# Attention over edges in chunks of 128 slots, and node phases with four PSUM banks

## The chip, the cores and the metric

The kernel runs on one core of a Trainium2 chip. The metric is the time of one execution on the device in microseconds (us). The engines are PE (TensorE), DVE (VectorE), ACT (ScalarE), POOL (GpSimd) and SP (SyncE); POOL's indirect DMAs gather table rows by a list of indices, one row for each of 128 partitions.

## The reference

A graph of 3125 nodes with 128 features and 50000 edges, sorted by destination, goes through four blocks, each with a layer norm and relu ahead and a residual behind:

```python
x = x + transformer_conv(transformer_conv(h))   # 2 layers, 8 heads, softmax over the edges of a destination
x = x + gat(gat(h))                             # 2 layers, 1 head, with self loops
x = x + edge_attention(h)                       # below
x = x + knowledge_graph(h)                      # rows of 474 relations, three softmax sums, three products
```

The change is in the third block, whose softmax runs over the edges of a *source*:

```python
q_e, k_e, v_e = q[src], k[tgt], v[tgt]
e = exp(clip(sum(q_e * k_e, -1) * SCALE, -10, 10))
out = segment_sum(e[..., None] * v_e, src) / (segment_sum(e, src)[..., None] + 1e-8)
out = out.reshape(n, 128) @ W_out.T
```

## The kernel before, in words

Nodes lie in 25 groups of 128 (`NTL`). The kernel alternates node phases, in which all nodes are normalised and projected into a table in DRAM, with stages over the edges. Five row layers (0 and 1 conv, 2 and 3 gat, 4 knowledge graph) work on 123 tiles in 31 batches of 4 (`BT`); in each, POOL gathers table rows (L807), DVE scores and weighs them, PE expands and sums by one-hot matrices, and SP writes the sums to DRAM and reads them back. After its layer's last gather POOL fetches 72 tiles of relation rows for layer 4 (`relations_ahead`, L816) into the same store, and SP writes them to DRAM (L617). POOL may start the next layer when the node phase's table has landed (`tabled_all`). Every engine's order is written out by hand; semaphores tie them.

**The query stage** (third block) lies between node phases 4 and 5. It works on edges sorted by source, so its keys (source x 4096 + destination) are sorted during layer 0 (L1720), counted per node group in layer 1 and placed in layer 2 (L1752 to L1774): a chunk is 512 slots (`SLOTS`) that all belong to one group of 128 sources, `GID` names the group of each and `OFFI` its first key. There are 122 chunks, the most that can be needed (`QB`, L31); a slot past its group's edges falls out of the one-hot, and slots past the last edge hold a padding key, whose destination is clipped to the last node (L1797). In layer 3 SP reads 122 offsets into a register and issues 122 DMAs of 512 keys (L672 to L680). After layer 3 PE turns them (L1317) and DVE splits them into `QDST` and `NLS` (L1792). A chunk is a batch n of 4 tiles:

- POOL gathers 4 x 128 rows of keys and values (L843 to L850), up to six batches ahead.
- PE turns the one-hots (L1329), loads the group into a register (L1333) and expands the queries of that group by four matmuls (L1339), two batches ahead; `q_sums` (L1344) adds four products into one PSUM bank.
- DVE multiplies, reduces, weighs (L1967, L1969, L1978), and `q_added` (L1983) loads the group into a register and adds the bank into that group's sums `QACC`.

**Node phases.** DVE runs `front(p, c)` for each chunk c of four groups (normalise, residual, layer norm), PE turns them (L1095), ACT copies the turned chunk to SBUF (L889), PE projects tile by tile into two PSUM banks in turn (L1110, waiting at L1103 until the tile two before was read), and DVE (phases 0, 1, 4, 5; `back`, L1455) or ACT (2, 3; `copied`) reads them. The orders:

```python
for i in range(last + 1):        # PE, L1160
    node_transposed(p, i)
    if i: node_projected(p, i - 1)
node_projected(p, last)
for c in range(NG):              # DVE, L1478
    front(p, c)
    if c and p in (0, 1, 4): back(p, c - 1)
```

Of the kernel before, what the change touches and what calls it, by code (L numbers as in the profile page):

```python
# [29 lines left out]
SHIFT = SLOTS.bit_length() - 1  # L30
QB = (E + NTL * (SLOTS - 1)) // SLOTS  # L31
# [37 lines left out]
def build(nc, a, out):  # L69
# [24 lines left out]
    with ExitStack() as ctx:  # L94
# [69 lines left out]
        GIDF = sb("GIDF", [P, QB])  # L164
        GID = sb("GID", [P, QB], i32)
        OFFF = sb("OFFF", [P, QB])
        OFFT = sb("OFFT", [P, QB])
        OFFI = sb("OFFI", [P, QB], i32)
        QKEY = sb("QKEY", [P, QB, BT], i32)
        QSRC = sb("QSRC", [P, QB, BT], i32)  # L170
        QDST = sb("QDST", [P, QB, BT], i32)
        NLS = sb("NLS", [P, QB * BT])
# [142 lines left out]

        psum = [ctx.enter_context(nc.psum_tensor(f"bank{n}", [P, 512], f32)) for n in range(8)]
# [8 lines left out]
        ps_pj = psum[4:6]  # L325
# [167 lines left out]
        def _(sp):  # L493
# [139 lines left out]
            def row_layer(l, p):  # L633
# [14 lines left out]
                for b in range(NB):  # L648
# [9 lines left out]
                    if l == 3:  # L658
                        keys_of_batches(b)
# [11 lines left out]

            def keys_of_batches(b):  # L672
                if b == 0:
                    sp.wait_ge(s_off, 1)
                    sp.wait_ge(s_sortedw, 16)
                for n in range(4 * b, min(4 * b + 4, QB)):
                    sp.load([regs[0]], OFFI[0:1, n:n + 1])
                    first = sp.snap(regs[0], min_val=0, max_val=P * NSORT - SLOTS)
                    sp.dma_start(SX[1 - in_order][n:n + 1, :],
                                 sorted_keys[bass.ds(first, SLOTS)].rearrange("(a c) -> a c", a=1)).then_inc(s_kb, 16)  # L680
# [51 lines left out]
        def _(pool):  # L732
# [100 lines left out]
            for l in range(4):  # L833
                tabled_all(l)
                for b in range(NB):
                    gather(l, b)
                relations_ahead(l)
# [5 lines left out]
            for n in range(QB):  # L843
                if n >= 6:
                    pool.wait_ge(Q["wt"], n - 5)
                for t in range(BT):
                    nc.gpsimd.indirect_dma_start(  # L847
                        out=q_edges(n)[:, t, :], out_offset=None, in_=table_q[:, :],
                        in_offset=bass.IndirectOffsetOnAxis(ap=QDST[:, n, t:t + 1], axis=0)
# [8 lines left out]
        def _(act):  # L858
# [32 lines left out]
            def copied(p, c):  # L891
                width = D + 2
                for t in G4[c]:
                    act.wait_ge(s_pj, projected(p, t))
                    if c >= 2:
# [3 lines left out]
                                         ps_pj[(JBASE[p] + t) % 2][:, 0:width], ACT.Copy).then_inc(s_pjr, 1)  # L899
# [167 lines left out]
            def tanh(t):  # L1067
# [4 lines left out]
                nc.scalar.activation(staged(c % 2, 384)[:, t % 4, :], ps_pj[(JBASE[6] + t) % 2][:, 0:3 * P],  # L1072
# [9 lines left out]
        def _(pe):  # L1082
# [15 lines left out]
            def node_projected(p, i):  # L1098
                j, group = HBASE[p] + i, blocks(p)[i]
                pe.wait_ge(s_ht, j + 1)  # L1100
                for n, (t, m) in enumerate(group):
                    if m == 0 and projected(p, t) > 2:
                        pe.wait_ge(s_pjr, projected(p, t) - 2)  # L1103
                    o_ = ps_pj[(JBASE[p] + t) % 2]
# [55 lines left out]
            def node_phase(p):  # L1160
                last = len(blocks(p)) - 1
                for i in range(last + 1):
                    node_transposed(p, i)
                    if i:
                        node_projected(p, i - 1)
                node_projected(p, last)

            def row_layer(l):
# [26 lines left out]
                def maxima_transposed(b):  # L1195
# [3 lines left out]
                    if l == 0 and 0 <= b - 1 - TURN0 < N_TURNS:  # L1199
                        pe.wait_ge(s_turned, b - TURN0)  # L1200
                    for i in range(len(tiles_of(b))):
# [63 lines left out]
                for b in range(NB):  # L1265
# [14 lines left out]
                    if l == 0 and 0 <= b - TURN0 < N_TURNS:  # L1280
# [6 lines left out]
                        last.then_inc(s_turnps, 1)  # L1287
                    if l == 0 and 1 <= b and b + AHEAD_OF - 1 < NB:
# [28 lines left out]
            pe.wait_ge(s_kb, 16 * QB)  # L1317
            for q in range(BT):
                last = nc.tensor.transpose(psum[2][:, q * P:(q + 1) * P], SX[1 - in_order][:, q * P:(q + 1) * P],
                                           ident[:])  # L1320
            last.then_inc(s_kbps, 1)
# [10 lines left out]
            def q_expansion(n):  # L1332
                pe.load(regs, GID[0:1, n:n + 1])  # L1333
                g = pe.snap(regs[0], min_val=0, max_val=NTL - 1)
# [3 lines left out]
                for t in range(BT):  # L1338
                    last = nc.tensor.matmul(ps_qe[n % 2][:, t * P:(t + 1) * P], OHT[:, n % 2, t, :],  # L1339
# [4 lines left out]
            def q_sums(n):  # L1344
                pe.wait_ge(Q["wt"], n + 1)
                if n >= 2:
                    pe.wait_ge(Q["acc"], n - 1)
# [696 lines left out]
```

## Time and profile before

| | |
|---|---|
| median of three runs | 4720.67 us (4719.67 to 4720.73) |
| the profiled execution | 4721.9 us, its span 4720.1 us |
| layers 0 and 1, with phases 1 and 2 behind them | 195 to 908, 908 to 1627 us |
| layers 2 and 3, with phase 3 between them | 1627 to 2242, 2331 to 2990 us |
| phase 4, query stage | 2990 to 3088, 3088 to 3727 us |
| phase 5 and relation rows, layer 4, phase 6 | 3727 to 3820, 3820 to 4675, 4675 to 4720 us |

In the page and in every view times are us from the start of the span. A row of the timeline has start, length, engine, line, instruction, what it writes and reads, how many were merged, and in brackets the idle time of its engine ahead of it with what ended that. The chain of waits goes back from the last instruction to what released each step; its share by engine is of the span. "issue" is time in which an engine waits for nothing that the profile shows.

### The profile page before, as it was taken

The page shows a single profiled execution, that of the slowest core. Times are in us where ns is not written, and L with a number is a line of the kernel's source. Part 1 is how long each engine was busy: PE and PEld are TensorE (multiplying, and loading weights), DVE is VectorE, ACT ScalarE, POOL GpSimd, SP SyncE. Part 2 cuts the span into 40 slices and gives each one's busy share as a digit, 9 for nine tenths or more (in the row PEclk, how much of TensorE's full clock was granted, in tenths as well). Part 3 has the DMA queues.
Part 4 walks back from the last instruction along what each step waited for, and adds up shares of the span by engine and source line. Part 5 has one row for each costly group of instructions (what it writes and reads, how often), then busy time and mean ns, then how long its engine had stood idle before and what let it go on. Part 6 is the DMA issues. An engine that isn't in the chain of part 4 may idle for free.

```text
span 4720.1 us, 54274 instructions
## 1 busy us (share of the span) xinstructions
PE 2952.9 (63%) x15235; PEld 2275.0 (48%) x15235; DVE 2351.9 (50%) x3691; ACT 1376.4 (29%) x4249; POOL 3331.3 (71%) x3510
## 2 busy tenths in 40 slices
PE   1476775456666456665456666466666428888887
PEld 0255554234444344554344444255655416666666
DVE  5587775355555533333222223544444436676764
ACT  0223231112221211111111111045454225555554
POOL 4477777677777677777777777567777677777770
PEclk7677676777676566666666665578888659999998
DMA  3355555544445433334533335343334664444453
GB/s 111 110 146 146 146 148 118 171 130 135 135 134 119 129 67 69 69 69 64 132 67 70 70 70 64 94 123 105 105 106 102 84 118 123 128 121 128 124 117 84
DMA packets 451856, 513.70 MB, mean 109 GB/s; under 512 B 131373, under 2 KB 351755, under 8 KB 451554
## 3 DMA queue, kind: packets, MB, share of 16 engines
q0 software_dynamic: 136032, 328.32, 32.0%
q1 hardware_dynamic: 315522, 181.88, 13.2%
q8 instruction: 126, 2.06, 0.2%
q14 instruction: 176, 1.44, 0.1%
HBM read 406.26 MB, written 103.59 MB: 108 GB/s over the span
## 4 chain that ended last, share of the span: by engine, by line
POOL 51%; issue 19%; DVE 14%; PE 11%; DMA 3%; SPq 1%; ACT 1%; DVEq 0%; POOLq 0%; ACTq 0%
POOL R L807 39%; POOL R L847 9%; PE bank L1230 3%; POOL R L828 2%; PE bank L1110 2%; DVE Z L1832 1%; DVE SCR L1830 1%; DVE SCR L1845 1%; PE bank L1235 1%; PE bank L1232 1%; DVE Z L1828 1%; DMA R<-table,IDX 1%; DMA R<-table_q,QDST 1%; PE bank L1239 1%; PE bank L1244 1%
## 5 line engine op out<-in xcount | busy, mean ns | idle before, releaser
L807 POOL DMA_INDIRECT R<-table,IDX x2460 | 2330.9, 948 | 831.2 <-issue 746.0
L1239 PE MATMUL bank<-R,OH 128*128 128x136 f32 (+1 forms) x3936 | 942.2, 412 | 164.2 <-DVE R L1916 84.2
L1239 PEld LDWEIGHTS bank<-R,OH 128*128 128x128 f32 x3936 | 809.9, 300 | 316.3 <-DVE R L1916 107.4
L936 ACT ACTIVATE OS<-bank 128x136 f32<-128x136 f32 (+2 forms) x615 | 199.4, 324 | 2147.0 <-PE bank L1248 1197.3
L1202 PE MATMUL bank<-ident,RMB 128*128 128x128 f32 x615 | 155.0, 399 | 842.8 <-DVE RMB L1858 842.8
L847 POOL DMA_INDIRECT R<-table_q,QDST x488 | 464.9, 953 | 197.6 <-issue 146.5
L1202 PEld LDWEIGHTS bank<-ident,RMB 128*128 128x128 f32 x615 | 98.8, 198 | 865.2 <-DVE RMB L1858 865.1
L1823 DVE TENSOR_TENSOR SCR<-bank,R 128x16 f32<-128x16 f32 (+1 forms) x62 | 11.5, 186 | 735.0 <-DMA R<-table,IDX 735.0
L1230 PE MATMUL bank<-R,OH 128*128 128x259 f32 x984 | 323.7, 412 | 0.0
L1890 DVE TENSOR_TENSOR SU<-SCR,bank 128x128 f32<-128x128 f32 (+4 forms) x155 | 35.5, 229 | 577.0 <-PE bank L1208 570.5
L1349 PE MATMUL bank<-R,OH 128*128 128x136 f32 x976 | 188.1, 350 | 182.7 <-DVE R L1978 182.7
L828 POOL DMA_INDIRECT R<-in_L_gnn_rel_emb,T4S x240 | 233.1, 971 | 98.3 <-issue 72.8
L964 ACT ACTIVATE R<-R,ET 128x128 f32<-128x128 f32 x984 | 299.3, 389 | 0.0
L1832 DVE TENSOR_TENSOR R<-bank,R 128x2048 f32<-128x2048 f32 (+1 forms) x62 | 140.9, 2273 | 281.1 <-DMA R<-table,IDX 269.9
L1349 PEld LDWEIGHTS bank<-R,OH 128*128 128x128 f32 x976 | 158.3, 239 | 213.0 <-DVE R L1978 213.0
L1967 DVE TENSOR_TENSOR R<-bank,R 128x512 f32<-128x512 f32 x122 | 84.4, 692 | 353.8 <-DMA R<-table_q,QDST 349.1
L1244 PE MATMUL bank<-OS,LAST 128*1 128x136 f32 (+2 forms) x920 | 258.4, 371 | 0.0
L1095 PE MATMUL bank<-ident,R 128*128 128x128 f32 x225 | 52.3, 366 | 240.0 <-DVEq L1453 240.0
L1867 DVE TENSOR_TENSOR_SCAN bank<-RST,FL,bank 8x512 f32<-8x512 f32 (+2 forms) x150 | 189.3, 1262 | 10.7 <-PE bank L1202 10.7
L903 ACT ACTIVATE OH<-iota_row,NLOC 128x128 f32<-128x128 f32 x615 | 194.6, 390 | 0.0
L1191 PE MATMUL bank<-QW,OHT 128*128 128x128 f32 (+1 forms) x1230 | 176.0, 280 | 22.4 <-DMA QW<-table 12.3
L1875 DVE TENSOR_TENSOR_SCAN MB<-RST,bank 8x512 f32<-8x512 f32 (+4 forms) x155 | 184.4, 1190 | 0.0
(313 smaller groups left out, 5475.6 us busy)
## 6 DMA issues: line engine op xcount, KB each, us to landing
R<-table,IDX POOLq DMA_INDIRECT x2460
outd<-OS SPq DMA_DIRECT2D x123, 193.5 KB
R<-rel_rows SPq DMA_DIRECT2D x90, 256.0 KB, 3.9
outd<-OS SPq DMA_DIRECT2D x246, 68.0 KB
outd<-OS SPq DMA_DIRECT2D x246, 64.5 KB
QW<-qtable SPq DMA_DIRECT2D x246, 64.0 KB
rel_rows<-R SPq DMA_DIRECT2D x10, 1536.0 KB, 6.4
RWA<-quad_of SPq DMA_DIRECT2D x31, 256.0 KB
```

The costliest lines, as they stand in the source:

```text
L807: nc.gpsimd.indirect_dma_start(out=kv[:, t - b * BT, s, 0:width], out_offset=None, in_=table[l][:, :], in_offset=bass.IndirectOffsetOnAxis ...
L828: nc.gpsimd.indirect_dma_start(out=relations(i)[:, s * D:(s + 1) * D], out_offset=None, in_=a["L3_gnn_rel_emb"][:, :], in_offset=bass.Indi ...
L847: nc.gpsimd.indirect_dma_start(out=q_edges(n)[:, t, :], out_offset=None, in_=table_q[:, :], in_offset=bass.IndirectOffsetOnAxis(ap=QDST[:, ...
L903: last = nc.scalar.activation(OH[:, slot, t - tiles[0], :], iota_row[:], ACT.Abs, bias=nloc[:, t:t + 1])
L936: nc.scalar.activation(OS[:, t % 4, 0:w], ps_o[t % 2][:, 0:w], ACT.Copy).then_inc(S["os"], 1)
L964: last = nc.scalar.activation(KGA[:, i, col:col + D], kv[:, i, c:c + D], ACT.Copy, scale=e[:, i, col // 130:col // 130 + 1])
L1202: last = nc.tensor.transpose(ps_rt[:, i * P:(i + 1) * P], RMB[:, 8 * i:8 * i + P], ident[:])
L1230: nc.tensor.matmul(ps_o[t % 2][:, 0:259], OH[:, g % 5, i, :], KGA[:, i * W + s, :], start=first, stop=end)
L1239: last = nc.tensor.matmul(ps_o[t % 2][:, 0:w], OH[:, g % 5, i, :], weighted(l, b)[:, i * W + s, :, :].rearrange("p h c -> p (h c)"), start ...
L1244: last = nc.tensor.matmul(ps_o[t % 2][0:1, 0:w], LAST[:, t - 1:t], OS[:, (t - 1) % 4, 0:w], start=False, stop=True, skip_group_check=True)
L1349: last = nc.tensor.matmul(ps_o[n % 2][:, 0:136], OH[:, n % 5, t, :], q_weighted(n)[:, 8 * t:8 * t + 8, :].rearrange("p h c -> p (h c)"), s ...
L1867: scan(ps_rt[0:h, 0:m], RST[0:h, k, 0, 0:m], ps_rt[0:h, 0:m], first, ALU.min, ALU.max).then_inc(S["sf"], 1)
```

## The change

Chunks have 128 slots, four of them, of any groups, make a batch; the count of batches is the most that can be needed, rounded up to fours (104 batches, 416 chunks). The offsets are laid one to a partition and POOL fetches the keys by four gathers in layer 3 after batch 8; PE turns them and DVE splits them in batch 20 of that layer. PE and DVE load a group for each chunk; each chunk's sums have a PSUM region of their own, and DVE adds the four one after the other. In node phases 1 to 5 PE projects a chunk right behind its turn, and in phases 1 to 6 the projections rotate through banks 4, 5, 2 and 3. Widths in the placing of layer 2 go from 122 to 416 columns, with the scratch in a weight store that is free by then.

```diff
@@ -27,8 +27,9 @@
-SHIFT = SLOTS.bit_length() - 1
-QB = (E + NTL * (SLOTS - 1)) // SLOTS
+SHIFT = P.bit_length() - 1
+QB = -(-((E + NTL * (P - 1)) // P) // BT)
+QC = QB * BT
...
@@ -313,6 +313,10 @@
+        def q_out(n, t):
+            bank, col = (psum[4 + n % 2], t * 136) if t < 3 else ((psum[6], psum[3])[n % 2], 0)
+            return bank[:, col:col + 136]
+
...
@@ -322,7 +326,10 @@
-        ps_pj = psum[4:6]
+
+        def ps_pj(p, t):
+            return psum[4 + t % 2] if p == 0 else (psum[4], psum[5], psum[2], psum[3])[t % 4]
+
...
@@ -668,16 +673,6 @@
                                  ).then_inc(s_ld[c], 16)
-
-            def keys_of_batches(b):
-                if b == 0:
-                    sp.wait_ge(s_off, 1)
-                    sp.wait_ge(s_sortedw, 16)
-                for n in range(4 * b, min(4 * b + 4, QB)):
-                    sp.load([regs[0]], OFFI[0:1, n:n + 1])
-                    first = sp.snap(regs[0], min_val=0, max_val=P * NSORT - SLOTS)
-                    sp.dma_start(SX[1 - in_order][n:n + 1, :],
-                                 sorted_keys[bass.ds(first, SLOTS)].rearrange("(a c) -> a c", a=1)).then_inc(s_kb, 16)
 
...
@@ -834,6 +829,14 @@
                     gather(l, b)
+                    if l == 3 and b == 8:
+                        pool.wait_ge(s_off, 1)
+                        pool.wait_ge(s_sortedw, 16)
+                        for q in range(BT):
+                            nc.gpsimd.indirect_dma_start(
+                                out=SX[1 - in_order][:, q * P:(q + 1) * P], out_offset=None,
+                                in_=sorted_keys.rearrange("(n a) -> n a", a=1),
+                                in_offset=bass.IndirectOffsetOnAxis(ap=OFFI[:, q:q + 1], axis=0)).then_inc(s_kb, 16)
                 relations_ahead(l)
...
@@ -1099,9 +1102,11 @@
                 for n, (t, m) in enumerate(group):
-                    if m == 0 and projected(p, t) > 2:
+                    if m == 0 and p == 0 and t >= 2:
                         pe.wait_ge(s_pjr, projected(p, t) - 2)
-                    o_ = ps_pj[(JBASE[p] + t) % 2]
+                    if m == 0 and p:
+                        pe.wait_ge(s_pjr, projected(p, t) - min(t + 1, 4))
+                    o_ = ps_pj(p, t)
                     lhs = HT[:, j % 2, n * P:(n + 1) * P]
...
@@ -1161,9 +1166,12 @@
                     node_transposed(p, i)
-                    if i:
+                    if p < 6:
+                        node_projected(p, i)
+                    elif i:
                         node_projected(p, i - 1)
-                node_projected(p, last)
+                if p == 6:
+                    node_projected(p, last)
 
...
@@ -1198,6 +1206,8 @@
+                    if l == 3 and b == 21:
+                        pe.wait_ge(s_nls, 1)
...
@@ -1285,6 +1295,13 @@
                         last.then_inc(s_turnps, 1)
+                    if l == 3 and b == 20:
+                        pe.wait_ge(S["exf"], nth(l, b) - (l + 1))
+                        pe.wait_ge(s_kb, 16 * BT)
+                        for q in range(BT):
+                            last = nc.tensor.transpose(ps_rt[:, q * P:(q + 1) * P],
+                                                       SX[1 - in_order][:, q * P:(q + 1) * P], ident[:])
+                        last.then_inc(s_kbps, 1)
                     if l == 0 and 1 <= b and b + AHEAD_OF - 1 < NB:
...
@@ -1314,11 +1331,6 @@
-            pe.wait_ge(s_kb, 16 * QB)
-            for q in range(BT):
-                last = nc.tensor.transpose(psum[2][:, q * P:(q + 1) * P], SX[1 - in_order][:, q * P:(q + 1) * P],
-                                           ident[:])
-            last.then_inc(s_kbps, 1)
...
@@ -1330,12 +1342,12 @@
             def q_expansion(n):
-                pe.load(regs, GID[0:1, n:n + 1])
-                g = pe.snap(regs[0], min_val=0, max_val=NTL - 1)
                 pe.wait_ge(Q["oht"], n + 1)
...
                 for t in range(BT):
+                    pe.load(regs, GID[0:1, BT * n + t:BT * n + t + 1])
+                    g = pe.snap(regs[0], min_val=0, max_val=NTL - 1)
                     last = nc.tensor.matmul(ps_qe[n % 2][:, t * P:(t + 1) * P], OHT[:, n % 2, t, :],
...
@@ -1344,11 +1356,11 @@
                 if n >= 2:
-                    pe.wait_ge(Q["acc"], n - 1)
+                    pe.wait_ge(Q["acc"], BT * (n - 1))
                 for t in range(BT):
-                    last = nc.tensor.matmul(ps_o[n % 2][:, 0:136], OH[:, n % 5, t, :],
+                    last = nc.tensor.matmul(q_out(n, t), OH[:, n % 5, t, :],
                                             q_weighted(n)[:, 8 * t:8 * t + 8, :].rearrange("p h c -> p (h c)"),
-                                            start=(t == 0), stop=(t == BT - 1))
+                                            start=True, stop=True)
                 last.then_inc(Q["ct"], 1)
...
@@ -1750,28 +1762,34 @@
-                link(stt(STB[:], SST[:, 1:NTL + 1], float(SLOTS - 1), SST[:, 0:NTL], ALU.add, ALU.subtract))
+                for k in range(0, QC, P):
+                    link(ts(IOTA[:, k:min(k + P, QC)], iota_row[:, 0:min(P, QC - k)], float(k), None, ALU.add))
+                link(stt(STB[:], SST[:, 1:NTL + 1], float(P - 1), SST[:, 0:NTL], ALU.add, ALU.subtract))
...
-                link(stt(STA[:], STB[:], -float(SLOTS), SST[:, 0:NTL], ALU.mult, ALU.add))
-                link(ts(OFFF[:], iota_row[:, 0:QB], float(SLOTS), STA[:, 0:1], ALU.mult, ALU.add))
+                link(stt(STA[:], STB[:], -float(P), SST[:, 0:NTL], ALU.mult, ALU.add))
+                link(ts(OFFF[:], IOTA, float(P), STA[:, 0:1], ALU.mult, ALU.add))
...
-                link(stt(GIDF[:], iota_row[:, 0:QB], STE[:, n:n + 1], GIDF[:], ALU.is_ge, ALU.add))
+                link(stt(GIDF[:], IOTA, STE[:, n:n + 1], GIDF[:], ALU.is_ge, ALU.add))
...
-                    link(ts(OFFT[:], iota_row[:, 0:QB], STE[:, n:n + 1], STB[:, n + 1:n + 2], ALU.is_ge, ALU.mult))
+                    link(ts(OFFT[:], IOTA, STE[:, n:n + 1], STB[:, n + 1:n + 2], ALU.is_ge, ALU.mult))
...
-                link(ts(OFFF[:], OFFF[:], float(P * NSORT - SLOTS), None, ALU.min))
-                copy(OFFI[:], OFFF[:]).then_inc(s_off, 1)
+                link(ts(OFFF[:], OFFF[:], float(P * NSORT - P), None, ALU.min))
+                for q in range(BT):
+                    m = min(P, QC - q * P)
+                    link(tt(OFFT[:, 0:m], OFFF[:, q * P:q * P + m], ident[:, 0:m], ALU.mult))
+                    link(reduce_(OFFD[:, q:q + 1], OFFT[:, 0:m], X, ALU.add))
+                copy(OFFI[:], OFFD[:]).then_inc(s_off, 1)
...
@@ -1788,16 +1806,16 @@
                         batches_placed()
+                elif l == 3 and b == 20:
+                    batch_keys()
 
...
                 dve.wait_ge(s_kbps, 1)
-                link(copy(QKEY[:].rearrange("p n t -> p t n"),
-                          psum[2][:].rearrange("p (t n) -> p t n", t=BT)[:, :, 0:QB]))
+                link(copy(QKEY[:], ps_rt[:, 0:QC]))
                 link(ts(QDST[:], QKEY[:], HALF - 1, None, ALU.bitwise_and))
...
                 link(ts(QSRC[:], QKEY[:], 12, None, ALU.logical_shift_right))
-                stt(NLS[:].rearrange("p (n t) -> p n t", t=BT), GIDF[:].unsqueeze(2).broadcast_to([P, QB, BT]), float(P),
-                    QSRC[:], ALU.mult, ALU.subtract).then_inc(s_nls, 1)
+                stt(NLS[:], GIDF[:], float(P), QSRC[:], ALU.mult, ALU.subtract).then_inc(s_nls, 1)
 
...
@@ -1981,13 +1998,14 @@
             def q_added(n):
-                dve.load([reg], GID[0:1, n:n + 1])
-                g = dve.snap(reg, min_val=0, max_val=NTL - 1)
                 dve.wait_ge(Q["ct"], n + 1)
-                if n:
-                    dve.wait_ge(Q["acc"], n)
-                total = QACC[:, bass.ds(g, 1), :].rearrange("p a c -> p (a c)")
-                tt(total, total, ps_o[n % 2][:, 0:136], ALU.add).then_inc(Q["acc"], 1)
+                for t in range(BT):
+                    dve.load([reg], GID[0:1, BT * n + t:BT * n + t + 1])
+                    g = dve.snap(reg, min_val=0, max_val=NTL - 1)
+                    if n or t:
+                        dve.wait_ge(Q["acc"], BT * n + t)
+                    total = QACC[:, bass.ds(g, 1), :].rearrange("p a c -> p (a c)")
+                    tt(total, total, q_out(n, t), ALU.add).then_inc(Q["acc"], 1)
 
```

## Rows read from the trace of the kernel before

**Rows 1.** The page: the chain of waits by engine; the queue of SP's DMAs.
```profile
POOL 51%; issue 19%; DVE 14%; PE 11%; DMA 3%; SPq 1%; ACT 1%; DVEq 0%; POOLq 0%; ACTq 0%
...
q1 hardware_dynamic: 315522, 181.88, 13.2%
```

**Rows 2.** Stages: span and length; PE, PEld, DVE, ACT, POOL busy; clock, DMA, GB/s.
```profile
2990.00:3080.00 90.00, 34.46 (x79) 18.23 (x79) 62.26 (x155) 10.48 (x29) 37.65 (x37) 0.63 0.29 89
3080.00:3088.00 8.00, 3.58 (x25) 2.77 (x24) 3.13 (x2) 2.59 (x4) 0.15 (x1) 0.98 0.98 358
3088.00:3640.00 552.00, 363.04 (x2167) 325.36 (x2168) 252.30 (x542) 273.71 (x762) 417.97 (x441) 0.84 0.37 107
```

**Rows 3.** Waits of POOL: us in total, times, longest.
```profile
POOL R L847 <- DMA rel_rows<-R: 49.2, 1, 49.2
POOL R L807 <- DMA table<-R: 24.8, 2, 14.4
```

**Rows 4.** Timeline of DVE in the query stage: batches 0, 109, 110 and 121.
```profile
3094.47 0.69 DVE L1967 TENSOR_TENSOR R<-bank,R 128x512 f32<-128x512 f32 x1 [10.68 <-DMA R<-table_q,QDST]
...
3641.18 0.69 DVE L1967 TENSOR_TENSOR R<-bank,R 128x512 f32<-128x512 f32 x1 [2.61 <-DMA R<-table_q,QDST]
3647.29 0.69 DVE L1967 TENSOR_TENSOR R<-bank,R 128x512 f32<-128x512 f32 x1 [3.75 <-DMA R<-table_q,QDST]
...
3723.16 0.69 DVE L1967 TENSOR_TENSOR R<-bank,R 128x512 f32<-128x512 f32 x1 [4.36 <-DMA R<-table_q,QDST]
```

**Rows 5.** Groups by line in the query stage: busy, mean ns, idle before.
```profile
L1339 PE MATMUL bank<-R,OHT 128*128 x960 | 172.1, 339 | 11.1 <-ACT OHT L1043 11.1
...
L1990 DVE TENSOR_TENSOR R<-R,bank 128x136 f32 x120 | 35.5, 296 | 1.2 <-issue 1.2
```

**Rows 6.** The group loads: ns min/median/max, whole span; then 3080 to 3100 us.
```profile
L1333 PEldq TENSOR_LOAD <-GID x122: 295/300/1016, 3082.3 to 3711.6; - x122
L1984 DVEq TENSOR_LOAD <-GID x122: 299/304/325, 3105.9 to 3727.6; - x122
...
L1333 PEldq TENSOR_LOAD <-GID x3: 955/966/1016, 3082.3 to 3085.0; - x3
```

**Rows 7.** Timeline of DVE in layer 2: a batch's first instruction.
```profile
1808.57 0.19 DVE L1823 TENSOR_TENSOR SCR<-bank,R 128x16 f32<-128x16 f32 x1 [10.12 <-DMA R<-table,IDX]
```

**Rows 8.** Timeline of phase 1: turns, projections and a copy.
```profile
870.90 3.86 PE L1110 MATMUL bank<-WB,HT 128*128 128x512 f32 x8
871.10 0.60 ACT L889 ACTIVATE HT<-bank 128x512 f32<-128x512 f32 x1 [8.49 <-PE bank L1095]
...
887.14 1.11 PE L1095 MATMUL bank<-ident,R 128*128 128x128 f32 x4 [3.30 <-DVEq L1453]
888.05 5.99 PE L1110 MATMUL bank<-WB,HT 128*128 128x512 f32 x8
...
896.17 0.43 PE L1095 MATMUL bank<-ident,R 128*128 128x128 f32 x1 [2.13 <-DVEq L1453]
```

**Rows 9.** Chain of waits in phase 4: start, length, what.
```profile
3021.44 1.11 PE bank L1095 x4
...
3026.68 0.33 DVE R L1468
3027.33 0.33 DVE R L1468
...
3035.89 1.11 PE bank L1095 x4
...
3073.96 0.48 PE bank L1095
...
3079.91 0.34 DVE R L1468
```

**Rows 10.** Timeline at the end of phase 2.
```profile
1619.90 3.05 PE L1110 MATMUL bank<-WG,HT 128*128 128x130 f32 x10
```

More of the change, by code:

```diff
@@ L163, in build @@
         STA = sb("STA", [P, NTL])
[L164 to L172, printed above, removed]
+        IOTA, OFFT, OFFF, GIDF = (WB[:, k * QC:(k + 1) * QC] for k in range(4))
+        OFFD = sb("OFFD", [P, BT])
+        OFFI = sb("OFFI", [P, BT], i32)
+        GID = sb("GID", [P, QC], i32)
+        QKEY = sb("QKEY", [P, QC], i32)
+        QSRC = sb("QSRC", [P, QC], i32)
+        QDST = sb("QDST", [P, QC], i32)
+        NLS = sb("NLS", [P, QC])
         RSIZE = 18688
@@ L657, in row_layer @@
                         row_starts(l, b + 1)
-                    if l == 3:
-                        keys_of_batches(b)
                     if l == 4 and 1 <= b < NB - 2:
@@ L848, in _ @@
                         out=q_edges(n)[:, t, :], out_offset=None, in_=table_q[:, :],
-                        in_offset=bass.IndirectOffsetOnAxis(ap=QDST[:, n, t:t + 1], axis=0)
+                        in_offset=bass.IndirectOffsetOnAxis(ap=QDST[:, BT * n + t:BT * n + t + 1], axis=0)
                     ).then_inc(q_gat[n % 6], 16)
@@ L898, in copied @@
                     nc.scalar.activation(staged(c % 2, width)[:, t - G4[c][0], :],
-                                         ps_pj[(JBASE[p] + t) % 2][:, 0:width], ACT.Copy).then_inc(s_pjr, 1)
+                                         ps_pj(p, t)[:, 0:width], ACT.Copy).then_inc(s_pjr, 1)
             def onehots(l, b, slot, nloc, tiles, done):
@@ L1071, in tanh @@
                     act.wait_ge(s_xn, c - 1)
-                nc.scalar.activation(staged(c % 2, 384)[:, t % 4, :], ps_pj[(JBASE[6] + t) % 2][:, 0:3 * P],
+                nc.scalar.activation(staged(c % 2, 384)[:, t % 4, :], ps_pj(6, t)[:, 0:3 * P],
                                      ACT.Tanh).then_inc(s_pjr, 1)
@@ L1457, in back @@
                     i = t - G4[c][0]
-                    ps = ps_pj[(JBASE[p] + t) % 2]
+                    ps = ps_pj(p, t)
                     dve.wait_ge(s_pj, projected(p, t))
@@ L1956, in _ @@
             row_layer(3)
-            batch_keys()
             node_phase(4)
@@ L2001, in _ @@
             q_added(QB - 1)
-            dve.wait_ge(Q["acc"], QB)
+            dve.wait_ge(Q["acc"], QC)
             node_phase(5)
```

## The prediction

> **What bounds the kernel now.** The page's chain of waits was read first [rows 1]: half of the span is POOL, issuing row gathers, with 19% of "issue" beside it, most of that the pause between two gathers. DVE and PE hold 14% and 11%. So an edit pays where it takes gathers off POOL or ends a stretch in which POOL stands still. The stage table [rows 2] prices a gather: 441 in 552 us of the query stage is 1.25 us each, four to a batch, 5.0 us a batch. In the same row DVE has 252.30 us of work and PE 363.04; over 110 batches that is 2.29 and 3.30 us of every 5.0, so both have slack.
>
> POOL's waits come next [rows 3]. It stood 49.2 us between layer 3 and the query stage, held by phase 4 and a write of relation rows behind it, and twice for a node table (14.4 us after phase 1; the other, 10.4, after phase 2). No such wait is listed for phases 3 and 5: there POOL is still fetching relation rows when the table is ready.
>
> The fourth view is DVE's first instruction of each query batch, which starts when that batch's rows have landed [rows 4]. From batch 0 (3094.47) to batch 109 (3641.18) the pitch is 5.02 us, POOL's pace. From batch 110 (3647.29) to 121 (3723.16) it is 6.90 us. The inputs explain the step: counting the sources by blocks of 128 nodes gives 24 groups of 1988 to 2147 edges and one of 814, which are 111 chunks of 512 slots. Batches 111 to 121 hold only padding, all of whose slots name the same table row, and their transfers land slower than POOL issues them.
>
> **The change, part by part.**
>
> *Chunks of 128.* With the same counts 404 chunks hold edges; the loop runs 416 in 104 batches, so 101 batches with edges (404/4) and 3 of padding. Before: 111 x 5.02 + 11 x 6.90 = 633 us. After: 101 x 5.02 + 3 x 6.90 = 528 us. That is **-105 us**, if POOL's pace still sets the stage. The 72 gathers saved are 18 x 5.02 = 90 of it; the padding that shrinks is the rest.
>
> *What a batch gains on DVE and PE.* DVE adds four results into their groups instead of one: three more additions at 0.296 us [rows 5], about 1.0 with the wait of each for the one before. Its register loads cost 0.304 each [rows 6] and can run on its sequencer while an addition runs. DVE goes from 2.29 to 3.3 us of 5.0. PE loads a register before each of four expansions instead of once: three more at 0.300, at worst all in series, 0.9, so from 3.30 to 4.2. The expansions themselves (172.1 us for 960 passes [rows 5]) do the same work; the four sums are the same matmuls into four places. Cover is left on both engines, so the price is nothing; without cover it would be 1.0 us x 104. The bounds are 0 and the slow load below.
>
> A rule speaks against this part: by the Trainium skill, "DMA: Bandwidth & Descriptors", section "Latency and other measured facts", a register load has a floor of about 600 ns; the rows say half of that, and by the page PE's batch would be 3.30 + 4 x 0.6 = 5.7 us (an estimate), the stage 593 us and the kernel about 4652 us. What the rows do show is three loads of 0.955 to 1.016 us at the stage's start [rows 6], in a stretch where the DMA engines were 98% busy; in the stage itself they are 37% busy [rows 2].
>
> *Fetching the keys.* SP loses 122 register loads and 122 DMAs of layer 3; it was not what ended that layer. POOL gets four gathers after batch 8 of layer 3, where it is back to back: 4 x 1.25 = **+5.0 us**, bounds 4 and 10, since a gather of 512-byte rows at arbitrary offsets has no row. Both waits put before them are for work of layers 0 and 2; behind them queue the layer's later gathers. PE's four turns and DVE's five key instructions move into batch 20; in such a layer DVE stands about 10 us of a batch waiting for rows [rows 7], which hides them. Batch 21's maxima wait for them on PE, also under that cover. Where the five stood, DVE next waited for layer 3's sums, so their going is worth nothing.
>
> *Placing the bins* in layer 2: 73 instructions widen from 122 to 416 columns. A pass over 512 columns is 0.69 us [rows 4], so at most some 0.5 more each, three a batch, under the same 10 us. POOL's gathers are a little longer beside a busy DVE: 37.65/37 = 1.02 us in phase 4 against 417.97/441 = 0.95 in the query stage [rows 2]. At 0.07 for each of the 73 that is 5 us; I take **+1**, bounds 0 and 5, as DVE's busy time here stays short.
>
> *Node phases.* Before, PE projects chunk i-1 only after it has turned chunk i, so DVE, whose order is front(i), back(i-1), stands for the whole projection. After, a chunk is projected while DVE works on the next front, and four banks let it run to its end unread.
>
> Phase 1 [rows 8]: the period is 887.14 to 896.17, 9.03 us. After, PE does turn (1.11 at the low clock), the wait for ACT's copy (0.60 and a little) and projection in series: from 1.1 + 0.7 + 3.86 = 5.7 to 1.1 + 0.7 + 5.99 = 7.8, so 1.2 to 3.4 a chunk over six, and some 3 at the end: 10 to 23. But POOL is busy with relation rows until 14.1 us before it now starts, so no more than 14.1 is paid. I take **-13**, bounds -6 and -14.1. What is late next is POOL.
>
> Phase 4 [rows 9]: a period runs from 3021.44 to 3035.89, 14.45 us. Its front takes from 3027.66 (end of the last reading) to 3035.89, 8.2; its four readings at 0.65 apart (3026.68 to 3027.33) 2.6. With PE hidden (turn 1.11, a copy of 0.60 and four projections of less than the 5.99 us of phase 1's wider ones [rows 8], in all under 8.2) DVE needs 10.8. That saves 3.6 in five periods, about 17, and at the end one projection of a chunk: from 3073.96 to 3080.25 is 6.3 us and becomes about 3.3. Together **-20 us** (bounds -12, with PE slow and the copies late, and -22); POOL's 49.2 us leave room. Next late there is still the write of relation rows.
>
> Phase 2 [rows 10]: DVE does no reading, so only the end gains: ten passes of 3.05 us behind the last turn become two, with a copy in between: **-1.5**, bounds 0 and -3. Phases 3 and 5 are hidden by POOL's relation fetches: 0; that cover gone, each would be worth what its last projection is. Phase 6 keeps its order, 0. The query stage's end gains three more additions for each of its last two batches, some 2 us before phase 5, under relation fetches after which POOL has no wait [rows 3].
>
> **The sum:** -105 + 5 + 1 - 20 - 13 - 1.5 = -133.5 us. The profiled execution took 4721.9 us with a span of 4720.1; that gives 4588.4. The median of the runs is 1.2 lower, 4720.67, and gives **4587 us**.
>
> **The rivals.**
>
> (a) *The register load becomes the bound (slower).* Place: PE's four loads before the expansions. At the 0.97 us of the first three [rows 6], in series, a batch takes 3.30 + 4 x 0.97 = 7.2 us, the stage 749: +116, the rest -28.5, so about 4808 us. It overtakes POOL from 0.43 us a load, and the kernel is slower from 104 x (3.30 + 4x) = 661, x = 0.77. For it: those rows. Against: the median of 122 loads is 0.300. Chance 4%. A milder case, loads at twice the row's 0.300 and all in series, takes 3.30 + 2.40 = 5.7 us a batch, 593 us for the stage and 4652 for the kernel; only the three loads at the start speak for it: 3%. It is what the floor on the Trainium skill's page "DMA: Bandwidth & Descriptors" would make of this stage.
>
> (b) *The slow end is not the padding* but belongs to the stage's end, whatever its batches hold. Then eleven slow batches stay and only 18 x 5.02 = 90 is saved: 4602 us. For it: only one place shows the slow pitch. Against: it begins at the batch that the counts name. 10%.
>
> (c) *The node phases give little.* PE now waits for ACT's copy within each chunk, and at a low granted clock (0.63 in phase 4 [rows 2]) the series turn, copy, projection is no shorter than before. Phase 1 gives 3, phase 4 12: 4605 us. For it: 5.99 us projections [rows 8]. Against: DVE's share of the period doesn't depend on the clock. 15%.
>
> (d) *The four key gathers move element by element* (their source is declared as rows of one element). That is 4 x 128 x 128 = 65536 packets; a packet of SP's queue took 13.2% of 16 engines over 4720 us for 315522 [rows 1], 0.032 us of one engine, so 129 us of all sixteen, in front of layer 3's rows: the gain is gone, about 4716 us. For it: nothing but the form of the call. Against: POOL's other gathers land whole rows. 2%.
>
> **The numbers.** My own case has 65%, the rivals 34% in the order above (4 and 3, 10, 15, 2), other things 1%. The range runs from the sum of the favourable bounds (-111, with the slow pitch gone from the last three batches too, +4, 0, -22, -14.1, -3: about 4575) to past (b) and (c), 4602 and 4605, and the sum of the unfavourable ones (-105, +10, +5, -12, -6, 0: 4613): **4573 to 4616 us**. A measurement tells 0.2%, some 9 us, from no change. Faster by more: 0.94; within: 0.02; slower by more: 0.04.
>
> **What would show it.** In the changed trace the query stage must have 416 gathers, still 1.25 us apart with "issue" between them, a batch pitch of 5.0, and the 6.9 us pitch only in the last three batches. PE's and DVE's load rows must stay near 0.30. POOL's wait after phase 4 must fall from 49 to some 29, the one after phase 1 to almost none. If POOL waits for DVE in the query stage, (a) holds; if phase 4 still shows DVE idle for projections, (c).

## The result, and the profile after

The changed kernel takes **4585.52 us** (median of four runs, 4576.13 to 4588.52) beside 4720.17 us for the kernel before on the same chip: a ratio of 0.9714, 95% interval 0.9697 to 0.973. The profiled execution took 4587.56 us, its span is 4585.8. The forecast was 4587.

The time goes where POOL's timeline says. The table takes POOL's first gather of each stage as the border; the last column is the term of the prediction's sum.

| stretch | before | after | change | predicted |
|---|---|---|---|---|
| relation fetch behind layer 0, phase 1 | 105.25 | 91.39 | -13.9 | -13 |
| layer 1 | 616.05 | 615.31 | -0.7 | 0 |
| relation fetch, phase 2 | 102.39 | 102.31 | -0.1 | -1.5 |
| layer 2 | 614.49 | 618.59 | +4.1 | +1 |
| relation fetch, phase 3 | 90.00 | 90.90 | +0.9 | 0 |
| layer 3 | 614.10 | 619.31 | +5.2 | +5 |
| relation fetch, phase 4 | 142.27 | 117.71 | -24.6 | -20 |
| query stage | 638.70 | 532.75 | -105.95 | -105 |
| phase 5, layer 4, phase 6 | 993.55 | 994.89 | +1.3 | 0 |

With 0.7 us less up to the end of layer 0 these make the 134.3 us of span.

The page's chain has hardly moved from [rows 1]; POOL is still what bounds the kernel:

```profile
POOL 52%; issue 19%; DVE 15%; PE 10%; DMA 3%; SPq 1%; ACT 1%; DVEq 0%; POOLq 0%; ACTq 0%
```

The stage table, columns as in [rows 2], has phase 4 and the query stage:

```profile
2990.00:3058.00 68.00, 39.47 (x89) 20.78 (x89) 57.25 (x143) 12.86 (x31) 32.02 (x33) 0.68 0.42 136
3058.00:3580.00 522.00, 382.35 (x2042) 298.21 (x2042) 319.93 (x808) 254.04 (x709) 394.08 (x416) 0.91 0.39 107
```

All 416 gathers start inside 522 us, 1.25 apart as before. In phase 4 DVE is busy for 57 of 68 us, where it had 62 of 90.

POOL's waits (us in total, times, longest) answer to [rows 3]: 49.2 has become 26.4, the 14.4 after phase 1 is gone, and 9.9 after phase 2 is left:

```profile
POOL R L850 <- DMA rel_rows<-R: 26.4, 1, 26.4
...
POOL R L802 <- DMA table<-R: 9.9, 1, 9.9
```

DVE's first instruction of a query batch, as in [rows 4]: batches 0 and 1, then 99 to 103, the last:

```profile
3064.79 0.69 DVE L1984 TENSOR_TENSOR R<-bank,R 128x512 f32<-128x512 f32 x1 [11.18 <-DMA R<-table_q,QDST]
3069.76 0.69 DVE L1984 TENSOR_TENSOR R<-bank,R 128x512 f32<-128x512 f32 x1 [3.15 <-DMA R<-table_q,QDST]
...
3560.43 0.69 DVE L1984 TENSOR_TENSOR R<-bank,R 128x512 f32<-128x512 f32 x1 [1.16 <-DMA R<-table_q,QDST]
3565.82 0.69 DVE L1984 TENSOR_TENSOR R<-bank,R 128x512 f32<-128x512 f32 x1 [1.43 <-PE bank L1351]
3572.81 0.69 DVE L1984 TENSOR_TENSOR R<-bank,R 128x512 f32<-128x512 f32 x1 [3.02 <-DMA R<-table_q,QDST]
3579.49 0.69 DVE L1984 TENSOR_TENSOR R<-bank,R 128x512 f32<-128x512 f32 x1 [2.72 <-DMA R<-table_q,QDST]
3586.08 0.69 DVE L1984 TENSOR_TENSOR R<-bank,R 128x512 f32<-128x512 f32 x1 [2.64 <-DMA R<-table_q,QDST]
```

The pitch is (3560.43 - 3064.79)/99 = 5.01 us. The last four steps take 25.65 us, 5.6 more than four of 5.01: the three into batches of padding alone 6.75 on average, and 5.39 the one into batch 100, whose last chunk is filled up with padding. The waits of DVE and PE from 3062 to 3560 us show what their cover was worth:

```profile
DVE R L1984 <- DMA R<-table_q,QDST: 109.8, 96, 11.2
DVE R L2008 <- DVE R L2008: 77.8, 291, 0.6
...
PE bank L1361 <- DVE R L1995: 114.6, 98, 1.7
```

Before, DVE waited 293 us for rows in 107 batches (2.7 each); now 1.1 each, since three of a batch's four additions each wait about 0.27 us for the one before. PE waits 1.2 us a batch. The register loads (ns, min/median/max) are as quick as in [rows 6]:

```profile
L1349 PEldq TENSOR_LOAD <-GID x416: 293/301/994, 3056.0 to 3577.2; - x139
L2003 DVEq TENSOR_LOAD <-GID x416: 296/303/324, 3076.2 to 3594.3; - x139
```

PE's turns in phase 4 give the period; [rows 9] had 14.45 us:

```profile
2991.18 1.11 PE L1098 MATMUL bank<-ident,R 128*128 128x128 f32 x4 [14.89 <-DVEq L1465]
...
3019.91 1.12 PE L1098 MATMUL bank<-ident,R 128*128 128x128 f32 x4 [3.80 <-DVEq L1465]
3030.28 1.11 PE L1098 MATMUL bank<-ident,R 128*128 128x128 f32 x4 [3.90 <-DVEq L1465]
...
3047.21 0.33 PE L1098 MATMUL bank<-ident,R 128*128 128x128 f32 x1 [0.26 <-DVEq L1465]
```

It is now 10.37 us. Before, DVE stood 18.8 us for projections between the first turn and the last:

```profile
DVE R L1467 <- PE bank L1110: 18.8, 17, 2.5
```

No such wait is left. PE waits for DVE ahead of a turn as it did before, 3.9 us instead of 8.7.

### The profile page after: what moved, and what is told of

The parts are those of the page before. It is cut to its first block, busy times and chain, and to the rows that moved or that the text cites. A ratio compares the mean times of both kernels' runs of the same rounds, so it can differ in the third digit from the quotient of the medians.

```text
span 4585.8 us, 54208 instructions
## 1 busy us (share of the span) xinstructions
PE 2916.3 (64%) x14875; PEld 2202.2 (48%) x14875; DVE 2413.3 (53%) x3925; ACT 1326.3 (29%) x4123; POOL 3267.0 (71%) x3442
## 4 chain that ended last, share of the span: by engine, by line
POOL 52%; issue 19%; DVE 15%; PE 10%; DMA 3%; SPq 1%; ACT 1%; DVEq 0%; POOLq 0%; ACTq 0%
POOL R L802 40%; POOL R L850 9%; PE bank L1240 3%; POOL R L823 2%; DVE Z L1850 1%; DVE SCR L1848 1%; DVE SCR L1863 1%; DVE Z L1846 1%; PE bank L1245 1%; PE bank L1242 1%; DMA R<-table,IDX 1%; PE bank L1249 1%; PE bank L1115 1%; DVE WB L1929 1%; DVE RWA L1929 1%
## 5 line engine op out<-in xcount | busy, mean ns | idle before, releaser
L1249 PEld LDWEIGHTS bank<-R,OH 128*128 128x128 f32 x3936 | 804.5, 298 | 312.2 <-DVE R L1937 104.6
L850 POOL DMA_INDIRECT R<-table_q,QDST x416 | 394.1, 947 | 152.8 <-issue 126.4
L1361 PE MATMUL bank<-R,OH 128*128 128x136 f32 x832 | 145.8, 327 | 128.3 <-DVE R L1995 128.3
L1351 PE MATMUL bank<-R,OHT 128*128 x832 | 201.6, 349 | 18.1 <-ACT OHT L1046 4.4
L1361 PEld LDWEIGHTS bank<-R,OH 128*128 128x128 f32 x832 | 121.8, 218 | 153.7 <-DVE R L1995 153.7
L1199 PEld LDWEIGHTS bank<-QW,OHT 128*128 128x128 f32 x1230 | 171.0, 215 | 32.6 <-DMA QW<-table 22.7
```

The lines of the kernel that those rows point to most:

```text
L850: nc.gpsimd.indirect_dma_start(out=q_edges(n)[:, t, :], out_offset=None, in_=table_q[:, :], in_offset=bass.IndirectOffsetOnAxis(ap=QDST[:, ...
L1199: last = nc.tensor.matmul(ps_qe[b % 2][:, i * P:i * P + hi - lo], OHT[:, g % 2, i, :], QW[:, k, i, lo:hi], start=True, stop=True)
L1249: last = nc.tensor.matmul(ps_o[t % 2][:, 0:w], OH[:, g % 5, i, :], weighted(l, b)[:, i * W + s, :, :].rearrange("p h c -> p (h c)"), start ...
L1361: last = nc.tensor.matmul(q_out(n, t), OH[:, n % 5, t, :], q_weighted(n)[:, 8 * t:8 * t + 8, :].rearrange("p h c -> p (h c)"), start=True, ...
```

## The experiments

**The two parts apart.** One kernel has the chunks alone (the changed kernel with the old node phases), one the phases alone (the kernel before with the new ones); the edit of the second is the reverse of this:

```diff
-            return psum[4 + t % 2] if p == 0 else (psum[4], psum[5], psum[2], psum[3])[t % 4]
+            return psum[4 + (JBASE[p] + t) % 2]
...
-                    if p < 6:
-                        node_projected(p, i)
-                    elif i:
+                    if i:
                         node_projected(p, i - 1)
-                if p == 6:
-                    node_projected(p, last)
+                node_projected(p, last)
```

> The changed kernel with the node phases as they were (two banks, a chunk projected only after the next one is turned). Theory (the two parts don't touch each other): the query stage keeps its 533 us from the first gather to the relation fetches behind it; phase 1's stretch grows by 13.9 us, phase 4 by 19.5 between its first and last turn and 2.9 behind the last, phase 2 by 1.5: 37.8 in all, so about 4623 us. Rival (part of the query stage's gain comes from the new phases, for example by a higher granted clock when the stage begins): the query stage is longer than 533 us and the time well over 4623. Second rival (the phases gave little, and the gain measured in phase 4 came from the shorter key handling before it): under 4605.

> The kernel before with the new node phases alone (four banks, turn and projection in one go), chunks of 512 slots. Theory: 4720 less the same 37.8 us, about 4682; the query stage keeps 638.7 us, layer 2 its 614.5 and layer 3 its 614.1, since the 4.1 and 5.2 us that these two gained in length belong to the placing of the bins and to the key gathers. Rival (the longer layer 2 is a matter of the new phases): layer 2 takes 618 here. Rival (phases and chunks overlap): the gains of this run and of the one with chunks alone don't add up to 134 us.

Measured: chunks alone 4623.72 us (ratio 0.9792, 0.9777 to 0.9807), phases alone 4681.17 us (0.9914, 0.9899 to 0.9929), where 4623 and 4682 were expected. Against the 4724.02 us of the kernel before in these runs the gains are 100.3 and 42.9 us, 143 in all; the whole change gained 134.7 in its own runs, so the parts add up within some 9 us, the 0.2% that a comparison can tell. The stretches are sharper. With chunks alone POOL's first query gather and its first relation fetch behind the stage lie 532.65 us apart, as with the whole change (532.75):

```profile
3096.44 0.94 POOL L850 DMA_INDIRECT R<-table_q,QDST  x1 [46.79 <-DMA rel_rows<-R]
...
3629.09 0.94 POOL L823 DMA_INDIRECT R<-in_L_gnn_rel_emb,T4S  x1 [11.60 <-DVE R L1990]
```

With phases alone layers 2 and 3 take 614.4 and 614.2 us, as before the change, so the 4.1 and 5.2 us belong to the chunks; phase 1's stretch takes 91.5, phase 4's 115.4. The query stage took 635.8 us where 638.7 was expected; 2.3 of these 2.9 us lie in the eleven batches of padding, whose pitch was 6.69 instead of 6.90.

**The order or the banks?** The changed kernel with four banks and PE's old order (the second part of the edit above alone).

> The changed kernel with its four PSUM banks, but with the old order of TensorE in phases 1 to 5 (a chunk is projected after the next one is turned). Theory (the order is what gains, the banks only make it possible: with the order undone and two banks the time was 4623.7 us): 4618 to 4625 us, phase 4's turns again about 14 us apart. Rival (the banks gain by themselves, TensorE had waited for the readers): near 4586.

Measured: 4625.7 us (0.9789, 0.9773 to 0.9805), phase 4's turns 13.8 to 14.6 us apart. The order gains; the banks by themselves gain nothing. The new order with two banks was not tried, so it is open whether it needs the four.

**The slow end.** The sort pads its list with one constant, whose destination field is then clipped to the last node. This edit gives every empty slot a key of its own, behind all real ones, in the kernel before and in the changed one:

```diff
-                link(nc.vector.memset(SX[0][:], PADKEY))
+                for k in range(0, NSORT, P):
+                    link(ts(SX[0][:, k:k + P], iota_row[:], 1.0 / HALF, row[:, 0:1], ALU.mult, ALU.add))
+                    link(ts(SX[0][:, k:k + P], SX[0][:, k:k + P], float(HALF), float(PADBASE + k), ALU.mult, ALU.add))
```

> The kernel before, with keys for the empty slots that differ from slot to slot, so that padding gathers name rows 400 to 511 of the table in turn instead of one and the same row. Theory (128 transfers that read one row land slower than POOL issues them): the pitch of 6.9 us in batches 110 to 121 falls to 5.02, the last batch starts about 21 us earlier, the time is about 4699 us. Rival (the slow pitch belongs to the end of the stage, whatever the rows): pitch and time stay, 4720. The eight instructions that make the keys run on VectorE in layer 0, at most 2 us if nothing covers them.

> The changed kernel with the same spread keys. Theory: the last four batches come 5.0 us apart instead of 5.4 to 7.0; the last batch starts 5.6 us earlier, about 4580 us. Rival (end of the stage): 4585.5 as before the edit.

Measured: 4704.86 us on the kernel before (0.9962, 0.9947 to 0.9977), 4578.52 us on the changed one (0.9695, 0.9681 to 0.9708). In the kernel before, batch 108, the next and batch 121 now start at

```profile
3639.84 0.69 DVE L1970 TENSOR_TENSOR R<-bank,R 128x512 f32<-128x512 f32 x1 [2.45 <-DMA R<-table_q,QDST]
3644.76 0.69 DVE L1970 TENSOR_TENSOR R<-bank,R 128x512 f32<-128x512 f32 x1 [2.56 <-DMA R<-table_q,QDST]
...
3704.75 0.69 DVE L1970 TENSOR_TENSOR R<-bank,R 128x512 f32<-128x512 f32 x1 [2.66 <-DMA R<-table_q,QDST]
```

which is 64.91/13 = 4.99 us a batch: the 6.90 of [rows 4] is gone. The query stage falls by 23.5 us there (615.18 for 638.70) and by 6.0 in the changed kernel (526.78 for 532.75). The first run's total gains less than the stage, because its phase 1 came out 6.9 us longer; the granted clock from 845 to 905 us was 0.64 there and 0.77 in the kernel before. With spread keys in both kernels the stage falls from 615.18 to 526.78, 88.4 us: that is what the 72 gathers saved are worth by themselves, and the rest of the 105.95 is padding.

**Register loads.** Two kernels repeat PE's load before each expansion, twice in the first and three times in the second:

```diff
-                    pe.load(regs, GID[0:1, BT * n + t:BT * n + t + 1])
+                    for _ in range(2):
+                        pe.load(regs, GID[0:1, BT * n + t:BT * n + t + 1])
```

> The changed kernel, with every register load of TensorE before an expansion issued twice (eight a batch). In the changed trace one batch of TensorE takes 3.7 us (sums 1.2, four expansions 0.50 apart, turns 0.6) and then waits 1.25 us. Theory (the load of 0.30 us sits in series with the expansions and is covered by that wait): the expansions move to 0.80 apart, the batch takes 4.9 of the 5.0 us, the time stays within 4585 to 4596 us. Rival (the milder case of the prediction's rival a: loads of 0.6 us in all make TensorE the bound at 5.7 us a batch): about 4656 us.

> The same with three loads before every expansion (twelve a batch). Theory (loads in series at 0.30 us): expansions 1.1 us apart, 3.7 + 8 x 0.30 = 6.1 us a batch, TensorE is the bound, 104 x 1.1 = 114 us more, about 4700 us. Rival (the sequencer fetches loads ahead while matmuls run): the pitch stays 5.0 us and the time 4586.

Measured: 4586.56 and 4586.28 us. They say nothing about loads: their traces hold 416 loads of PE like the changed kernel's, the repeated ones are gone from the program. They stand as two more timings of it. The next kernel needs both its loads:

```diff
-                    pe.load(regs, GID[0:1, BT * n + t:BT * n + t + 1])
-                    g = pe.snap(regs[0], min_val=0, max_val=NTL - 1)
+                    k = slice(BT * n + t, BT * n + t + 1)
+                    pe.load(regs, GIDA[0:1, k])
+                    pe.load(regs2, GIDB[0:1, k])
+                    g = pe.snap(regs[0], min_val=0, max_val=12) + pe.snap(regs2[0], min_val=0, max_val=12)
```

> The changed kernel with the group number kept in two halves, so that TensorE needs two register loads and an addition before every expansion (832 loads in place of 416; in the two runs with repeated loads the compiled program held 416, so they said nothing). Two more instructions of VectorE in layer 2 make the halves. Theory (a load of 0.30 us stands in series with its expansion and is covered by the 1.25 us that TensorE waits in each batch): expansions 0.80 apart or a little more, 4.9 of 5.0 us a batch, time 4585 to 4600 us. Rival (the prediction's milder case of a: 5.7 us a batch): about 4656 us. Rival (loads run ahead of the matmuls): expansions stay 0.50 apart, 4586.

Measured: 4667.17 us (0.9876, 0.986 to 0.9893), so the theory's 4585 to 4600 failed and the first rival's 4656 is near. PE's timeline has the four expansions of a batch, two passes each:

```profile
3302.50 0.48 PE L1356 MATMUL bank<-R,OHT 128*128 x2 [0.20 <-issue]
...
3303.46 0.48 PE L1356 MATMUL bank<-R,OHT 128*128 x2 [0.48 <-issue]
...
3304.42 0.48 PE L1356 MATMUL bank<-R,OHT 128*128 x2 [0.48 <-issue]
...
3305.54 0.79 PE L1356 MATMUL bank<-R,OHT 128*128 x2 [0.63 <-issue]
```

They stand 0.96 us apart and more, in the changed kernel 0.50: the second load and the addition together cost 0.46 in series, not the 0.30 that the expectation had put for the load alone. That is 1.84 us a batch, over the 1.2 that PE waited. PE became the bound: from 3070 to 3560 us DVE now waits for its expansions, and hardly for rows.

```profile
DVE R L1991 <- PE bank L1356: 89.3, 80, 1.9
...
DVE R L1991 <- DMA R<-table_q,QDST: 5.9, 4, 2.9
```

The pitch rose to 5.86 us. The loads and additions alone would give 5.01 + 1.84 - 1.17, about 5.7 (an estimate); the granted clock of the stage also fell, from 0.91 to 0.77. How much of the 0.46 is the load and how much the addition was not tried.

**Layer 2's four microseconds.** In layer 2 of the changed kernel a placing instruction begins at 1801.36 and a gather just behind it:

```profile
1800.24 0.94 POOL L802 DMA_INDIRECT R<-table,IDX  x1 [0.30 <-issue]
...
1801.36 0.64 DVE L1779 SCALAR_TENSOR_TENSOR WB<-WB,STE 128x416 f32<-128x416 f32 x1
...
1801.49 1.32 POOL L802 DMA_INDIRECT R<-table,IDX  x1 [0.30 <-issue]
...
1803.12 0.94 POOL L802 DMA_INDIRECT R<-table,IDX  x1 [0.30 <-issue]
```

The second gather takes 0.38 longer than the first. Of the 492 gathers 31 overlap placing instructions and no other work of DVE; their mean is 1.07 us, and they hold 3.8 of the 4.1 us. The 163 that overlap only other work of DVE have a mean of 0.944, as have the 277 that overlap none. So not a busy DVE lengthens a gather, but some of its instructions. The placing repeats three instructions: the first and the last read two wide tiles, the middle one reads one, and the seven gathers that begin under a middle one are not longer. To tell more, two kernels, run once each, add 75 useless instructions, 416 columns wide, to layer 1 and as many to layer 3 of the changed kernel:

```diff
+                            link(ts(WB[:, QC:2 * QC], WB[:, 0:QC], 1.0, None, ALU.add))
...
+                            link(tt(OFFT, IOTA, OFFF, ALU.add))
```

These stand three times a batch in batches 2 to 26, the first line in layer 1, the second in layer 3. The second kernel has in place of both a reduction of the same columns:

```diff
+                            link(reduce_(OFFD[:, 0:1], IOTA, X, ALU.add))
```

> The changed kernel with 75 useless instructions of VectorE in layer 1 and 75 in layer 3 (three a batch in batches 2 to 26, 416 columns wide): in layer 1 they read one operand from SBUF, in layer 3 two. Theory (a gather that starts while VectorE holds the port through which it takes its second operand waits until that instruction ends; in layer 2, 49 such instructions cost 4.1 us): layer 3 is 3 to 9 us longer than its 619.3, layer 1 keeps its 615.3. Rival (any busy VectorE lengthens gathers): both layers grow by about the same. Second rival (chance): neither does.

> The changed kernel with 75 useless reductions of VectorE (416 columns of SBUF to one, three a batch in batches 2 to 26) in layer 1 and as many in layer 3, in the places where the run before had additions of a constant (layer 1, 5.4 us longer) and of two tiles (layer 3, 7.0 us longer). Theory (what lengthens a gather is an instruction that holds VectorE's second port, by two operands in SBUF or by the fast form of an addition of a constant, and a reduction does neither): layer 1 keeps its 615.3 and layer 3 its 619.3 us within 1 us. Rival (any busy VectorE lengthens gathers): both grow by 4 to 7 us.

POOL's gathers of layers 1 and 3 in the changed kernel (busy us, mean ns):

```profile
L802 POOL DMA_INDIRECT R<-table,IDX x492 | 465.4, 946 | 149.9 <-issue 149.9
...
L802 POOL DMA_INDIRECT R<-table,IDX x492 | 464.4, 944 | 149.9 <-issue 149.9
```

Measured with the additions: layer 1 takes 620.70 us (+5.4), layer 3 626.35 (+7.0), the run 4600.07. The same two rows:

```profile
L802 POOL DMA_INDIRECT R<-table,IDX x492 | 470.7, 957 | 150.0 <-issue 150.0
...
L802 POOL DMA_INDIRECT R<-table,IDX x492 | 471.3, 958 | 150.1 <-issue 150.1
```

Of these, 3.8 and 5.4 us lie in the 25 and 35 gathers that begin under an addition. With the reductions the layers take 615.67 and 619.33 us, the run 4582.81:

```profile
L802 POOL DMA_INDIRECT R<-table,IDX x492 | 465.8, 947 | 149.9 <-issue 149.9
...
L802 POOL DMA_INDIRECT R<-table,IDX x492 | 464.4, 944 | 149.9 <-issue 149.6 <-DVE R L1944 0.3
```

The reductions kept DVE as busy (0.58 us each, the additions 0.40 and 0.59) and cost nothing that these runs can tell. Adding a constant, which I had expected to be harmless, is not. By the Trainium skill, "SBUF — State Buffer", section "Who interferes with whom", DVE and GpSimd share a pair of ports, for which an instruction with two inputs in SBUF contends against a GpSimd instruction that reads SBUF, which an addition of a constant can take for its fast mode, and which a reduction never takes. All three agree with these runs.

**A version with three repairs.** The changed kernel with the spread keys; the relation rows written in phase 4 as soon as they are fetched; and the bins placed with chunks along the partitions, which makes the placing instructions 25 columns wide instead of 416 (four of 128 columns and four matmuls turn the groups back into a row):

```diff
                 if c == 3:
-                    relations_out(3, 0)
-            for k in (1, 2):
-                relations_out(3, k)
+                    for k in range(3):
+                        relations_out(3, k)
...
+                for q in range(BT):
+                    link(ts(MSK[:, q, :], STE[:], CID[:, q:q + 1], None, ALU.is_lt))
+                    link(reduce_(GCOL[:, q:q + 1], MSK[:, q, :], X, ALU.add))
```

> The changed kernel with three repairs: spread keys for the empty slots (as in the run with that alone), the writes of relation rows issued in phase 4 as soon as they are fetched instead of behind the last table rows, and the bins placed with chunks along the partitions (36 narrow instructions and four matmuls in place of 73 wide ones). Theory: the first saves 5.9 us, the second lets the query stage start when the node table is written, 3058.2 - 3053.4 = about 4.8, the third takes the 4.1 us out of layer 2: 4585.5 - 14.8, about 4571 us. Rival for the second (the relation writes only move in front of the table's own writes and delay them): no gain there, 4576. Rival for the third (layer 2's length has another cause): layer 2 keeps 618.6 us, 4575.

Measured: **4573.4 us** (0.9682, 0.9669 to 0.9696), where 4571 was expected, and the fastest of the kernels here; its span of 4570.8 is 15.0 below the changed kernel's. Each repair shows in its own stretch: query stage 527.60 (-5.2), phase 4 112.57 (-5.1), layer 2 614.18 (-4.4). POOL's first query gather now waits for the node table itself:

```profile
3050.02 0.94 POOL L855 DMA_INDIRECT R<-table_q,QDST  x1 [20.57 <-DMA table_q<-R]
```

## Why the prediction was right, and where its terms were off

The total came within 1.5 us of the forecast. That closeness is partly luck: layer 2 missed by 3.1 us and phase 2 by 1.4 one way, phase 4 by 4.6 the other, and four runs of the changed kernel spread over 12 us. The two large terms held by their mechanism.

**The query stage** came out as put: 101 batches at POOL's pace and a slow end, -105.95 for -105. That the slow end is the padding, argued from the counts alone, is shown by the spread keys; rival (b) falls.

**Cover on DVE and PE** held, and is smaller than the prediction had it for DVE: it put the work at 3.3 us of 5.0, with only about 0.1 for the additions' waits for each other. These waits come to 0.8 a batch, and 1.1 us of cover are left. On PE 1.2 are left, where the prediction had at least 0.8.

**Rival (a)** did not occur, but its mechanism is real: another load and an addition per expansion put the kernel at 4667 us, near the 4652 of its milder case. The loads stayed at 0.30 us. The Trainium skill's floor of about 600 ns ("DMA: Bandwidth & Descriptors", section "Latency and other measured facts") is not what these 416 loads show, so the measurement decides against that milder case.

**The key gathers** cost 5.2 us for the 5 predicted, four at 1.25; rival (d) falls:

```profile
L836 POOL DMA_INDIRECT Z<-sorted_keys,OFFI x4 | 3.8, 945 | 1.2 <-issue 1.2
```

**The bins** are the term that was mis-sized: "+1, bounds 0 and 5, as DVE's busy time here stays short" became +4.1, and 2.4 to 5.2 over the nine traces with the wide placing. The prediction had the effect and its upper bound, 0.07 us for each of 73 instructions, but took busy time as its measure. What counts is whether an instruction with two wide inputs in SBUF is already running as a gather starts; then the gather takes up to 0.44 us longer.

**Phase 4** gave 24.6 for 20. From the first turn to the last it takes 56.03 us for 75.50, -19.5 (the prediction had 17: its period of 10.8 is 10.3), and behind the last turn 10.95 for 13.89, -2.9 (it had 3.0). From turn to turn all nine traces in the new order have 56.0 to 56.1 us, the four in the old one 74.5 to 75.5. The other 2.2 us lie ahead of the first turn, in layer 3's tail (from POOL's first relation fetch to the first turn), which took 48.4 to 52.9 us over the thirteen traces, in either order; they are not shown to come from the change.

**Phase 2** shows the same in reverse. Behind its last turn the last copy comes 2.19 us later instead of 3.64, the 1.5 predicted; but layer 1's tail took 52.81 for 51.14 and gave it back (51.1 to 52.8 over all traces). In both tails the granted clock moved with the time (0.63 to 0.56 in layer 1's, 0.56 to 0.66 in layer 3's); that it is the cause was not tried.

**Phase 1** saved 15.7 us from its first turn to its last (31.18 for 46.86), of which 13.9 count: POOL's first gather of layer 1 now follows its relation fetch after 0.30 us.

```profile
866.17 0.60 PE L1098 MATMUL bank<-ident,R 128*128 128x128 f32 x4
867.46 3.70 PE L1115 MATMUL bank<-WB,HT 128*128 128x512 f32 x8 [0.69 <-ACT HT L892]
871.00 0.60 PE L1098 MATMUL bank<-ident,R 128*128 128x128 f32 x4
...
894.03 0.94 POOL L802 DMA_INDIRECT R<-table,IDX  x1 [0.30 <-issue]
```

The period is 4.83 us, under the 5.7 to 7.8 of the prediction, which counted the turn at 1.11: it takes 0.60 here, and the granted clock of the phase is 0.92 where it was 0.77. The term came out all the same, since POOL's fetch caps it, as the prediction said. Rival (c) falls with the run of phases alone.

## What to carry to other kernels

When one engine issues back to back, count its instructions first: 72 gathers fewer were about 90 of the 134 us. What else is wanted from its stretches can be read as its waits at the borders, and a phase is worth shortening only down to the work that this engine has there anyway. Cover should be read as the idle time that an engine really has in a step, with its waits for itself, not as the step less its busy time.

## What was not expected of the hardware

Gathers of 128 rows that all name one row landed at 6.9 us for four in the kernel before and 6.75 in the changed one, gathers of different rows within POOL's pace of 5.0; two kernels show it by the keys alone. An indirect gather that starts under an instruction of DVE with two wide inputs in SBUF takes up to 1.38 us in place of 0.94, one that starts under an addition of a constant 1.10 on average; 75 reductions a layer left the gathers as they were. And in the old order phase 1's stretch varied with the run, 105.3 to 112.2 us over four kernels; in the new order it was 91.1 to 91.9 in all traces, because POOL's fetch sets it.
